# Gate and up: transforms, folds and the sums of w2 in another place of the pass

### Which function is being tuned?

```python
up_gate = jnp.einsum('bsd,hd->bsh', x, W1)       # D 2048 -> H 8192
up_lin = jnp.einsum('bsd,hd->bsh', x, W3)
hidden = jax.nn.silu(up_gate) * up_lin
hidden = fwht(hidden)                            # Walsh-Hadamard over H
out = jnp.einsum('bsh,dh->bsd', hidden, W2)
...
x = x + attention(xn) + ffn(xn)                  # xn = layernorm(x)
```

### Which lines change?

TensorE: of the four transforms of a pass, the second (`had(k, 1)`) moves from the end of the pass to behind the first group of the next, the third and fourth one group further. The four folds stand one group further on, each behind a group of `P2` or `P7`. VectorE: `w2_sums(k)` moves from ahead of the additions of both `m` to between those of `m` = 0 and those of `m` = 1. At the end of the stage the second transform of the last pass stands behind the first tile of the down stage.

```diff
@@ -739,26 +739,25 @@
                         e.wait_ge(dv_f.h, dv_f.at(("hid", 0, k - 1)))
                     group(ps_a[m], A[m][:, 0:1024], "a11", c, True, False, ("P1", m, u, c))
                     if m == 0 and k > 0:
-                        had(k - 1, 2)
+                        had(k - 1, 1)
+                    if m == 1 and k > 0:
+                        had(k - 1, 3)
                     if k > 0:
                         e.wait_ge(dv_f.h, dv_f.at(("c21", m, k - 1)))
                     if c == 0:
                         e.wait_ge(dv_f.h, dv_f.at(("t2", m, u)))
                     group(ps_b[m], tw2[m][:], "s2", c, True, False, ("P6", m, u, c))
                     if m == 0 and k > 0:
-                        had(k - 1, 3)
-                    if m == 1:
-                        fold(k, 0)
+                        had(k - 1, 2)
                 for m in range(2):
                     e.wait_ge(ac_f.h, ac_f.at(("s1", m, k)))
                     group(ps_a[m], A[m][:, 1024:2048], "a12", c, False, True, ("P2", m, u, c))
-                    fold(k, 1 if m == 0 else 3)
+                    fold(k, 0 if m == 0 else 2)
                     e.wait_ge(dv_f.h, dv_f.at(("u2", m, k)))
                     if c == 0:
                         e.wait_ge(dv_f.h, dv_f.at(("t4", m, u)))
                     group(ps_b[m], B[m][:, 0:1024], "s3", c, False, False, ("P7", m, u, c))
-                    if m == 0:
-                        fold(k, 2)
+                    fold(k, 1 if m == 0 else 3)
                 for m in range(2):
                     if k > 0:
                         e.wait_ge(dv_f.h, dv_f.at(("c12", m, k - 1)))
@@ -770,9 +769,9 @@
                 for m in range(2):
                     e.wait_ge(dv_f.h, dv_f.at(("c22", m, k)))
                     group(ps_c[m], B[m][:, 1024:2048], "s4", c, False, True, ("P3", m, u, c))
-                had(k, 1)
-        for tt in range(2):
-            down_tile(e, 0, tt)
+        down_tile(e, 0, 0)
+        had(2 * NU - 1, 1)
+        down_tile(e, 0, 1)
         had(2 * NU - 1, 2)
         down_tile(e, 0, 2)
         had(2 * NU - 1, 3)
@@ -1147,8 +1146,9 @@
                     hidden(0, k, sg, ps_a[1])
                 e.wait_ge(pe_f.h, pe_f.at(("P7", m, u, c)))
                 e.tensor_tensor(q3[m][:], q1[m][:], ps_b[m][:], ALU.add).then_inc(dv_f.h, dv_f.up(("u3", m, k)))
-            w2_sums(k)
             for m in range(2):
+                if m == 1:
+                    w2_sums(k)
                 e.wait_ge(pe_f.h, pe_f.at(("P5", m, u, c)))
                 e.wait_ge(dv_f.h, dv_f.at(("u3", m, k)))
                 e.tensor_tensor(q3[m][:], q3[m][:], ps_c[m][:], ALU.add).then_inc(dv_f.h, dv_f.up(("c22", m, k)))
```

### What does the profiler show before the change?

The page is one execution under the profiler, slowest core; times in us unless marked ns, Lnnn a source line. Parts: engine busy times, 40 slices in busy tenths (PEclk is TensorE's granted clock), DMA queues, the critical chain, the costliest instruction groups (busy, mean ns, idle before and its releaser), DMA issues.

```text
span 3857.9 us, 56730 instructions; the slowest of 8 cores (3839.8 to 3857.9 us)
## 1 busy us (share of the span) xinstructions
PE 3599.1 (93%) x17088; PEld 1625.8 (42%) x17088; DVE 1971.6 (51%) x3806; ACT 1214.3 (31%) x2178; POOL 178.7 (5%) x332
## 2 busy tenths in 40 slices
PE   3799999999869999999999999999979999999998
PEld 2344444444324444444444444444434444444444
DVE  6566676667646666666656666666631211112111
ACT  5466666666742223223222223222210000000000
POOL 0000000000000000000000000000000000100000
PEclk9899999999989999999999999999989999999999
DMA  6112222222145466545655566545669667985663
GB/s 198 23 27 49 42 51 44 36 41 42 31 84 119 122 140 134 126 109 129 142 120 113 123 142 131 125 113 130 142 190 294 256 245 267 267 289 218 229 240 131
DMA packets 209795, 526.07 MB, mean 136 GB/s; under 512 B 13408, under 2 KB 142432, under 8 KB 181344
## 3 DMA queue, kind: packets, MB, share of 16 engines
q1 hardware_dynamic: 156544, 298.02, 23.7%
q0 software_dynamic: 45184, 167.79, 23.7%
q10 hardware_dynamic: 7776, 56.63, 4.1%
HBM read 507.71 MB, written 148.90 MB: 170 GB/s over the span
## 4 chain that ended last, share of the span: by engine, by line
PE 75%; DVE 10%; DMA 6%; issue 6%; ACT 2%; DVEq 0%; SPq 0%; ACTq 0%; POOL 0%; POOLq 0%
PE ps_o L818 24%; PE ps_b L703 14%; PE ps_c L703 7%; PE ps_a L703 7%; PE bank_b L555 6%; PE bank_a L555 4%; DMA w_scr<-w2xy 3%; PE bank_c L555 3%; PE bank_s L651 2%; DVE us L1093 2%; PE bank_o L674 2%; PE ps_h L726 1%; DMA ust<-us_scr 1%; PE ps_h L715 1%; DVE hid L1090 1%
## 5 line engine op out<-in xcount | busy, mean ns | idle before, releaser
L818 PE MATMUL ps_o<-w2st,ust 128*128 128x512 f16 x4224 | 914.6, 379 | 29.1 <-DMA w2st<-w_scr 25.8
L818 PEld LDWEIGHTS ps_o<-w2st,ust 128*128 128x128 bf16 x4224 | 413.4, 98 | 529.3 <-issue 32.5
L703 PE MATMUL ps_a<-x,wa 128*128 128x512 f16 x2048 | 485.3, 380 | 24.0 <-DMA wb<-w 23.9
L1228 ACT ACTIVATE attn<-bank_s,rk 128x512 bf16<-128x512 f32 (+3 forms) x640 | 396.7, 622 | 243.8 <-PE bank_s L651 96.1
L870 DVE SCALAR_TENSOR_TENSOR cacc<-ps_o,cacc 128x512 f32<-128x512 f32 x192 | 125.2, 687 | 658.7 <-PE ps_o L818 658.5
L703 PEld LDWEIGHTS ps_a<-x,wa 128*128 128x128 f16 x2048 | 198.1, 98 | 262.8 <-issue 29.9
L1002 DVE TENSOR_TENSOR zs<-zs,attn 128x512 bf16<-128x512 bf16 (+3 forms) x640 | 244.4, 383 | 121.6 <-ACT attn L1228 46.9
L1366 ACT ACTIVATE w2xy<-ps_h 128x512 f16<-128x512 f32 x256 | 151.3, 599 | 308.4 <-PE ps_h L726 178.6
L703 PE MATMUL ps_b<-s2x,tw 128*128 128x512 f16 x1024 | 242.1, 379 | 0.0
L703 PE MATMUL ps_c<-s1x,tw 128*128 128x512 f16 x1024 | 241.9, 379 | 0.0
L703 PE MATMUL ps_b<-x,tw 128*128 128x512 f16 x1024 | 241.9, 379 | 0.0
(11 more groups left out here) (115 smaller groups left out, 4033.3 us busy)
## 6 DMA issues: line engine op xcount, KB each, us to landing
ust<-us_scr SPq DMA_DIRECT2D x112, 1024.0 KB, 11.1
us_scr<-us SPq DMA_DIRECT2D x64, 896.0 KB, 8.2
w2st<-w_scr ACTq DMA_DIRECT2D x54, 1024.0 KB, 10.3
w_scr<-w2t SPq DMA_DIRECT2D x64, 640.0 KB, 10.4
wa<-w POOLq DMA_DIRECT2D x64, 512.0 KB, 12.1
wb<-w POOLq DMA_DIRECT2D x64, 512.0 KB, 15.6
w2in<-w2p POOLq DMA_DIRECT2D x64, 512.0 KB, 6.4
ust<-so_scr SPq DMA_DIRECT2D x28, 1024.0 KB, 6.9
```

What stands on the lines that cost most here:

```text
L703: mm = e.matmul(bank[:], lhs[:, dc * 128:(dc + 1) * 128], xop(x, dc, c), start=(start and dc == 0), stop=(stop and dc == 7), skip_group_ch ...
L818: m = e.matmul(ps_o[tt][:], ust[wr][:, o:o + 128], rhs[:, j * 512:(j + 1) * 512], start=(kb == 0 and j == 0), stop=(kb == KB - 1 and j == 7))
L1228: e.activation(attn[g % 5][:, off:512], bank_s[g % 2][:, off:512], AF.Square, scale=rk[h % 2][:, j:j + 1]).then_inc(ac_g.h, ac_g.up(("sq", ...
```

### How long did it take before?

| | before |
|---|---|
| median of 3 runs | 3861.85 us (3861.61 to 3885.89) |
| profiled execution, its own time | 3859.44 us |
| span of its slowest core | 3857.9 us |
| TensorE busy | 3599.1 us (93%) |
| VectorE busy | 1971.6 us (51%) |
| ScalarE busy | 1214.3 us (31%) |
| TensorE busy, 1500 to 2000 us | 483.37 us |
| VectorE busy, 1500 to 2000 us | 313.18 us |
| granted TensorE clock, 1500 to 2000 us | 1.00 |

### What did the forecast say?

TensorE was taken to set the time in the gate and up stage. Fold waits gone less the worse odd wait gave -20 us, the store +10, down-stage loads +3: -7, so 3855 us, 3832 to 3884 in 8 cases of 10.

### Faster or slower?

New time over old: 0.994, so faster.

The change makes the kernel 0.6% faster: 3843.32 us median of 9 runs against 3864.63 us of 9 runs of the kernel before, ratio 0.994 with a 95% interval of 0.9921 to 0.9959. In some executions of every kernel here one die, or both, had a lower granted clock, which pulls medians up, so for the experiments I give ratios, which leave most of these out, and times of single executions at the full clock.

A forecast was written before the change was run, and what follows sets the result against it.

The forecast's parts named there:

- The fold waits go: TensorE in gate and up: waits before folds, 17.2 us, vanish as folds move 1.7 us back; 27 us gained with restarts.
- The odd wait stays, 7 us worse: TensorE's wait before hidden-tile transforms in odd passes remains, 1.3 us a pair of passes instead of 1.1: 7 us back.
- The store of w2 lands later, 10 us: Landing 1.7 to 2.5 us later delays the folds' first copy; 0 to 0.6 us new wait in 32 passes, about 10.
- The loads of the down stage start 3 us later: At the start of the down stage: its loads start some 3 us later, adding 3 us to the sum.
- The strongest way to the other side: Store of w2 lands the full 3.7 us later, third fold waits 1.8 us in 32 passes: +58 us, 3903 us total.

### Why was the prediction right, and which step of it was off?

The kernel became faster because transforms and folds stand one group of products later on TensorE. That alone, with the sums of w2 left at their old place, took 3794.3 and 3798.9 us, where the kernel before takes about 3864.6 and the change 3843.3. The other half of the change, the sums of w2 between the additions of gate and those of up, gives some 45 us of that back. The predicted time was 3855 us with a range of 3832 to 3884; the range holds the measured 3843.3, and the point was 12 us too high: a gain of 7 us was forecast, 21 were measured.

The parts can be laid side by side by the length of the gate and up stage, each time on the core with the shortest stage, which hardly waits for the store (at most 3.1 us listed): 1715.5 us before; 1691.6 with only the folds moved; 1677.2 with only the transforms moved; 1649.5 with both; 1693.7 with both and the sums. The two moves on TensorE bring 66.0 us, the sums cost 44.2, and 21.8 are left. Because of those remaining waits such differences are good to some 3 us.

**"The fold waits go", 27 us.** Right. All 63 waits for a subtraction of VectorE are gone. With the transforms already moved, the folds brought 27.7 us of stage (1677.2 to 1649.5); alone they brought 23.9, and the kernel took 3839.3 us.

**"The odd wait stays, 7 us worse."** Right, and for the reason given. VectorE's gap-free chain in the odd passes cost 38.3 us before (1715.5 less 1677.2) and costs 44.2 after: 5.9 us more. It shows in another shape: 34.9 us of waits at one place became 18.5 us before the last transform and 15.7 us before the last group of up, since the addition for it stands behind the sums of w2. What the prediction didn't draw from its own count is that this cost is not a leftover of the old kernel but is made anew by the move of the sums: with them put back, TensorE comes to the transform 0.69 us after the hidden product is there, and both waits are zero. Putting them back in the odd passes alone gave the same, 3789.9 to 3797.0 us.

**"The store of w2 lands later, 10 us."** The mechanism was right, the size of this term was off. In the passes read, one on the slowest core of each kernel, the first copy starts when the store has landed. These are the first groups of `ps_c` of the pass before it, in the kernel before and in the kernel after:

```profile
1509.20 1.89 PE L703 MATMUL ps_c<-s1x,tw 128*128 128x512 f16 x8
```

```profile
1510.91 1.89 PE L703 MATMUL ps_c<-s1x,tw 128*128 128x512 f16 x8
```

The copy began 21.4 us behind that group in the kernel before (at 1530.58) and 23.6 us behind it in the kernel after (at 1534.49): 2.2 us later, inside the 1.7 to 2.5 forecast. But the third fold was held in only 12 odd passes of 32 on the worst core, and only 1 to 7 folds on the others, and the kernel before had such waits too, 7 on its slowest core. With ScalarE's wait for the store put two copies later, where it holds no fold, the kernel after took 3831.0 to 3833.4 us instead of 3840.7 to 3847.4, some 10 less: about the 10 us forecast, as a whole.

The kernel before, however, already paid for it: the stage of its slowest core is 7.7 us longer than the shortest (1723.2 less 1715.5). And the slowest core's span is 20.0 us above the fastest's in the kernel before, 20.2 after the change, and 11.7 with the wait moved (means of 12, 6 and 3 executions). Mean against mean the stage became 19.8 us shorter, shortest against shortest 21.8, so the change added some 2 us. The step that failed is that the full price was charged to the change and nothing was taken off for what was already paid. The 2 us are a difference of stage lengths: no run moved the wait in the kernel before, and in the two profiled executions alone the slowest core's excess over the shortest stage grew from 7.7 to 17.1 us (1710.8 less 1693.7).

The Trainium skill, DMA: Bandwidth & Descriptors, "Queues, rings and completion order", states that each DMA engine takes turns between the queues that have work for it, packet by packet. The spread of landings fits that, but no run here took the weight loads away, so that they hold the store is argued and not shown: on one core of the kernel after this store of 256 KB landed in 3.4 to 16.0 us, 6.1 in the median, and a slow one that the timeline shows, 15.7 us from 1518.75 to 1534.49, is that of an even pass, in which 2 MB of weights had been requested 5 to 7 us ahead of it. The 640 KB store issued 0.4 us ahead of it by the same engine is another candidate.

**"The loads of the down stage start 3 us later."** They do start later, and still the term is 0. Counted from the last start of a product on `ps_a`, SyncE issues the first load of the finished w2 sums after 11.8 us in the kernel before (2835.8 to 2847.6) and after 16.0 us in the kernel after (2823.3 to 2839.3), 4.2 us later. But the first tile of the down stage starts 38.8 us after that product before and 38.6 us after the change, and TensorE waits 25.8 and 25.4 us for the load. The step that failed is that a later issue was taken for a later landing. In both kernels the 16 DMA engines are busy without a break for the last 31 us of that time (shares of 1.00 and 1.01), so it looks as if the amount to be moved sets the landing and not the moment of issue; no run tests this.

The terms as measured, -28 for the folds, +6 for the odd passes, +2 for the store, 0 for the down stage, give -20 where -7 was forecast; measured were -21 (3843.3 less 3864.6). All four misses lay on the same side, so none hid another. The strongest way to the other side, a store that lands the full 3.7 us later and holds the third fold 1.8 us in all 32 odd passes, did not occur: in the pass read it landed 2.2 us later, and the fold was held in 12 passes at most.

### What carries over to other kernels?

When one engine's stream is full, look at each of its waits as slack on two axes: the consumer can be put later by a piece of work that doesn't need it (here one group of 1.73 us cleared waits of 0.3 to 1.4 us), and the producer's queue must not get other work ahead of that result. Changes that come in a bundle should be split by the passes they act in: the same seven sums cost nothing that can be told in even passes and 44 us in odd ones, where the producer has no gap. And a wait that a change makes worse is to be priced as a difference from what the kernel before paid for it, core by core, since the slowest core sets the time.

### What did the runs show of the hardware?

The waits that a profile lists are less than what they cost. After the change, waits of 18.5 and 15.7 us, 34.2 in all, cost 43.5 us of stage (1693.0 on a core without store waits, less 1649.5 with both waits gone); before, 34.9 us cost 38.3, and the 17.2 us of fold waits cost 27.7. These costs are differences of stage lengths between kernels. In one place it can be read directly: a wait for VectorE listed as 0.85 us stands in a gap of 1.00 us between two groups.

With its waits gone, TensorE was busy 499.07 of 500 us at a granted clock of 1.00, so this stage, with six accumulation banks and some 30 small in-order operations of VectorE in each pass, ran almost without gaps. How few us the placing leaves there is shown by the slack of 0.69 us before the last transform.
